# Constant products on TensorE in a metaformer block's waits, and one square root moved ahead of copies

### What does this kernel compute?

```python
# x: (T=4, B=32, N=49, C=128); weights Wq, Wk, Wv, Wp: (128, 128)
n = layernorm(x)                                  # over C
q, k, v = (lif(n @ W.T) for W in (Wq, Wk, Wv))    # 0/1 spikes
# lif, along T: h = v + (x - v) * sg; s = (h >= 1); v = h * (1 - s)
y = einsum(q, k, v) * 16 ** -0.5                  # linear attention, 8 heads, no softmax
x = x + lif(lif(y) @ Wp.T + bp)
t = layernorm(x)
gate = softmax(t @ Wg); the two largest of 8, scaled to a sum of 1
x = x + sum over the two experts of score_e * (gelu(t @ W1[e] + b1[e]) @ W2[e] + b2[e])
```

### What does the change do?

TensorE gets products of constants whose result nobody reads, all into the PSUM bank OUT_BANK. There are 16 fp32 products of 128 columns as soon as `ones` is set, and 4 more after the product with Wg. There are 8 bf16 products of 384 columns at the end of slot 15, ahead of `count_before`, and in slot 16 there are 2 ahead of `turn_kv`, 3 behind it, and 5 behind the turn of piece 0. ScalarE computes the square root for tiles 4 to 6 (`spread(0, 0)`) ahead of the first three copies of q, k and v instead of behind them.

```diff
                 if slot < 0:
+                    spread(0, 0)
                     act.wait_ge(sg_ready, 1)
                     for it in ring[slot][0][1:4]:
                         copy_item(it)
-                    spread(0, 0)
...
         def _(pe):
+            def stay_busy(n):
+                for _ in range(n):
+                    pe.matmul(PS[:, OUT_BANK, 0:128], ones[:], ones[:], start=True, stop=True)
+
+            def stay_busy_late(n):
+                pe.wait_ge(res_added, sum(at < BLOCKS for at in norm2_slot.values()))
+                for _ in range(n):
+                    pe.matmul(PS[:, OUT_BANK, 0:3 * C], identb[:], wpT[:].rearrange("p a c -> p (a c)"), start=True,
+                              stop=True)
+
+            pe.wait_ge(pools, 1)
+            stay_busy(16)
             pe.wait_ge(consts, NCONST)
             pe.wait_ge(w_in, 16 * 6)
             for i in range(4):
                 m = pe.transpose(PS[:, 0, i * 128:i * 128 + 128], wrow[:, i, :], identf[:])
             m.then_inc(w_turned, 1)
             pe.matmul(PS[:, GATE_BANK, 0:E], ones[:], Wg_s[:], start=True, stop=True).then_inc(wg_summed, 1)
+            stay_busy(4)
             pe.wait_ge(w_ready, 1)
...
+                if slot == BLOCKS:
+                    stay_busy_late(2)
                 if 1 <= slot <= BLOCKS:
                     turn_kv(slot - 1)
+                if slot == BLOCKS:
+                    stay_busy_late(3)
...
                 elif products:
                     turn_piece(0, 0, 0)
+                    stay_busy_late(5)
...
                 for k in products[-1:]:
                     piece_products(k)
+                if slot == BLOCKS - 1:
+                    stay_busy_late(8)
                 for g in gate_group(slot, 0):
                     count_before(g)
```

### Where does the old version spend its time?

One profiled execution on the slowest core, in us unless ns is written; L12 is line 12 of the kernel. 1 busy time (PEld: TensorE's weight loads), 2 busy tenths in 40 slices (PEclk: granted clock), 3 DMA queues, 4 the chain that ended last, 5 costly groups with the idle time before them and its releaser, 6 DMA issues.

```text
span 448.3 us, 9973 instructions
## 1 busy us (share of the span) xinstructions
PE 334.5 (75%) x2586; PEld 278.4 (62%) x2586; DVE 349.5 (78%) x1415; ACT 287.8 (64%) x689; POOL 236.4 (53%) x239
## 2 busy tenths in 40 slices
PE   2765768757367556354589998999999999999870
PEld 2442435424144334223379888999999899999870
DVE  5799999999999979999846566887555655589881
ACT  3576676667575584654577578666656566689761
POOL 6000000028378418665465677777777777756551
PEclk9978867667588856765589999999999999999995
DMA  5931111102221323425545433533333333926853
GB/s 147 293 111 29 18 20 18 20 22 61 49 49 39 56 62 61 124 87 156 137 131 150 137 94 108 154 88 89 91 87 86 86 86 95 327 75 188 261 154 106
DMA packets 63974, 46.52 MB, mean 104 GB/s; under 512 B 29345, under 2 KB 57033, under 8 KB 63920
## 3 DMA queue, kind: packets, MB, share of 16 engines
q1 hardware_dynamic: 55760, 32.00, 27.9%
q0 software_dynamic: 6720, 12.97, 9.4%
q10 hardware_dynamic: 1440, 0.94, 0.8%
HBM read 25.24 MB, written 19.91 MB: 101 GB/s over the span
## 4 chain that ended last, share of the span: by engine, by line
PE 49%; DVE 34%; ACT 6%; DMA 4%; issue 4%; DVEq 1%; POOL 0%; ACTq 0%; POOLq 0%; SPq 0%
PE PS L1720 20%; DVE U L1478 6%; DVE H_all L1456 6%; DVE VV L1468 5%; PE PS L1696 5%; PE PS L1704 5%; PE PS L1706 4%; PE PS L1705 4%; DVE stats L919 3%; PE PS L1566 3%; PE PS L1683 3%; ACT XN L688 2%; DMA rows_in<-by_expert 2%; DVE spikes L1490 2%; PE PS L1557 2%
## 5 line engine op out<-in xcount | busy, mean ns | idle before, releaser
L646 POOL DMA_INDIRECT by_expert<-XG,place x98 | 109.4, 1117 | 152.7 <-DVE place L1080 124.7
L631 POOL DMA_INDIRECT by_token<-osp,target x112 | 120.0, 1071 | 49.1 <-issue 48.2
L790 ACT ACTIVATE hid<-PS,b1c 128x256 f32<-128x256 f32 x224 | 89.1, 476 | 40.9 <-PE PS L1706 38.1
L1720 PE MATMUL PS<-W_s,hid 128*128 x896 | 109.1, 275 | 1.5 <-DVE osp L1264 1.5
L1720 PEld LDWEIGHTS PS<-W_s,hid 128*128 128x128 f32 x896 | 105.6, 192 | 2.4 <-issue 1.9
L1566 PE MATMUL PS<-xT,wT 128*128 128x392 f32 (+1 forms) x102 | 58.7, 704 | 1.4 <-ACT xT L699 1.4
L1264 DVE TENSOR_TENSOR osp<-PS,b2b 128x256 f32<-128x256 f32 x56 | 23.7, 423 | 45.0 <-PE PS L1720 44.3
L1704 PE MATMUL PS<-rows_high,w_high 128*128 128x256 f32 x176 | 53.4, 303 | 3.6 <-DVE rows_low L1248 2.5
L1468 DVE SCALAR_TENSOR_TENSOR VV<-H_all 128x98 f32<-128x98 f32 (+3 forms) x200 | 52.6, 282 | 1.2
L1706 PE MATMUL PS<-rows_high,w_low 128*128 128x256 f32 x176 | 49.6, 282 | 0.0
L1705 PE MATMUL PS<-rows_low,w_high 128*128 128x256 f32 x176 | 49.5, 281 | 0.0
(11 more groups left out here) (201 smaller groups left out, 562.4 us busy)
## 6 DMA issues: line engine op xcount, KB each, us to landing
rows_in<-by_expert SPq DMA_DIRECT2D x54, 130.0 KB
H_all<-by_token SPq DMA_DIRECT2D x4, 896.0 KB, 7.0
H_all<-in_L_ffn_W SPq DMA_DIRECT2D x12, 256.0 KB, 3.0
X<-in_x SPq DMA_DIRECT2D x6, 448.0 KB, 6.5
out<-X SPq DMA_DIRECT2D x6, 448.0 KB
xT<-in_L_ffn_W SPq DMA_DIRECT2D x4, 512.0 KB
by_token<-osp,target POOLq DMA_INDIRECT x112, 2.6
xT<-by_token SPq DMA_DIRECT2D x2, 896.0 KB, 11.2
```

Of the source, the lines that this page charges most:

```text
L631: pool.indirect_dma_start(by_token, bass.IndirectOffsetOnAxis(ap=target[b][:, a:a + 1], axis=0), rows_out[b][:, a, :], None, bounds_check= ...
L646: pool.indirect_dma_start(by_expert, bass.IndirectOffsetOnAxis(ap=place[g % SENDING][:, k, r:r + 1], axis=0), XG[g % SENDING][:, r, :], No ...
L790: nc.scalar.activation(hid[b][:, hb, :], PS[:, UP_BANK + hb, 0:ROWS], ACT.Gelu, bias=b1c[:, bass.ds(e * HB + hb, 1)]).then_inc(gelu_done, 1)
L1720: m = pe.matmul(PS[:, down_bank(j), a * 128:a * 128 + 128], hid[b % 2][:, hb, a * 128:a * 128 + 128], w2_rows[:, bass.ds(first * HB * C + ...
```

### How long did it take before?

| what | value |
|---|---|
| time, median of 3 runs | 452.06 us |
| the profiled execution's own time | 450.26 us |
| its span | 448.3 us |
| TensorE (PE) busy | 334.5 us, 75% |
| VectorE (DVE) busy | 349.5 us, 78% |
| ScalarE (ACT) busy | 287.8 us, 64% |
| GpSimd (POOL) busy | 236.4 us, 53% |
| mean granted clock of TensorE | 0.848 of full speed |
| chain that ended last, by engine | PE 49%, DVE 34%, ACT 6%, DMA 4%, issue 4% |

### Faster or slower?

The kernel now needs 0.99% less time.

The changed kernel took 446.48 us (median of 6 runs, 446.02 to 447.75), against 451.69 us for the kernel before (median of 6 runs, 449.96 to 657.5). The ratio is 0.9901, with a 95% interval of 0.988 to 0.9922: about 4.5 us (3.5 to 5.4), or 1%, faster. The plain medians differ by 5.2 us; the ratio is that of the fast runs, without the slow one of 657.5 us. The profiled execution took 446.02 us with a span of 443.9 us, where the one before had 448.3.

The account below looks back on a forecast made before the run. The prediction took the chain that ended last, VectorE's after the start, as the bound. Start 2.0 plus slot 16 2.4 gave 4.4 us off 451.2: 446.8 us, 8 times in 10 between 443.5 and 450.5.

Parts of the forecast that it names:

- The first term: Start, first block: with the square root ahead of the copies, VectorE's first spike step begins at about 13.7, saving 1.3 us.
- The second term: Start: constant products bring TensorE to its upper clock by the six half-block products, so the third copy comes 0.7 us earlier.
- The chain is VectorE's from there on: From the first spike step on, VectorE holds the chain, so the start's gain counts as 2.0 us.
- The third term: Slot 16: constant products fill existing waits and bring the upper clock early, saving 2.4 us around `up` of piece 0.
- The forecast's own three pieces: Slot 16: products ahead of `up` shrink 1.0 us, its first quarter comes 0.7 sooner, the 0.5 between GELUs and `up` shrinks.
- The late products don't hold up the turns: Slot 16: constant products fill waits already there; the contrary, no clock rise and turns held up, belonged to the 454 us case.
- The way to 454 us: Strongest contrary case: 16 first products over 6 us, first transposes some 2 us late, late products hold up turns; 454 us.

### Why was the prediction right, and where its sum was off?

The time was forecast at 446.8 us in a range of 443.5 to 450.5, from 451.2 less 4.4, and came out at 446.48. The main cause of the gain is that two stretches of one chain became shorter. Ahead of the first block, TensorE at 1.7 times the pace and the earlier square root brought VectorE's first spike step from 15.01 to 12.39 us. In slot 16, TensorE's upper clock took 1.73 us from the way between the last spikes and the first finished piece. With the start's two parts alone (the square root moved, and the 16 + 4 constant products) the kernel took 448.10 us, 3.0 us less by the ratio (2.0 to 3.9). With the products of slots 15 and 16 alone it took 450.69, 0.8 less (0.05 to 1.5; the medians differ by only 0.15). With all it took 446.48, 4.5 less (3.5 to 5.4). The parts add up within their intervals. How the gain splits is less sure: by the times two thirds are the start's, by the marks in the two traces (1.88 us ahead at the last spikes, 3.61 at the first finished piece) about half.

- **The first term, the square root, 1.3 us: right.** The prediction said that the first step waits for a norm that stands behind the third copy. With nothing but the square root moved, the step came at 13.71, 1.30 us earlier. The kernel took 449.23 us, 1.6 less by the medians and 2.3 by the ratio (1.6 to 3.1), which is more than this mark explains.
- **The second term, a third copy 0.7 us earlier: right in kind, mis-sized.** It measured 1.3 us (12.30 against 13.60 for its end). The half-block products themselves gave 0.84 of it: from the start of the first to the start of the third copy it took 1.82 us and not 2.66. The other 0.47 I had not counted: the turn of the first four tiles, which stands ahead of them, also ran faster (0.66 us against 1.12), so the products began at 10.05 and not at 10.52. With the start's products alone and the old place of the square root, the step came at 13.70, 1.31 us earlier. The start thus measured 2.62 us and not 2.0.
- **"The chain is VectorE's from there on", so that all of it arrives: not quite.** By the last spikes 0.7 of the 2.62 us were gone in the trace. The traces of all seven changed kernels (this one and the six of the experiments) lose 0.2 to 0.8 us there against the trace before, even the one in which only slots 15 and 16 were changed and which had gained nothing at the start: it was 0.22 us behind. So some 0.2 of the loss probably belongs to the one execution that was profiled before. Whether the rest is the change's was not settled; from slice 4 on the clock goes up and down at other moments in each execution.
- **The third term, slot 16, 2.4 us: mis-sized, it measured 1.73.** The first `up` began 0.77 us earlier counted from the last spikes (1.0 forecast), its first quarter was done 0.52 sooner (0.7 forecast), table load and GELUs gained 0.10, and the 0.5 between the GELUs and the second `up`, which TensorE had filled with other products at the lower clock, shrank by 0.42; the second `up` took 0.08 longer. These sum to 1.73. The forecast's own three pieces, 1.0, 0.7 and at most 0.5, came to little more than 2.2, so its 2.4 was high already. The mechanism stood in the prediction: behind the fast `up` it is ScalarE that holds up the second one. It is shown by the kernel in which ScalarE had loaded the table of GELU beforehand: TensorE's wait of 1.16 us ahead of the second `up` vanished, the way from the last spikes to the first finished piece shrank by the same 1.16 us, and the kernel took 445.17 us.
- **The late products don't hold up the turns: right**, for those of slots 15 and 16. The way to 454 us, on which the 16 first products last over 6 us and put off the first turns by some 2 us, was real in kind and small. In the execution of the start's parts alone the 16 products took 6.55 us and cost 0.25 us at the first step; in the changed kernel's trace they took 5.71 and cost nothing. The first turn was put off by 0.9 us there (7.46 against 6.57 in the kernel before) and not by 2.
- **What the prediction didn't have:** the trace before lost 0.9 us near 390 us, where TensorE waited for the rows of a piece, and the trace after lost nothing there. That wait was 0, 0.3, 0.6 and 1.7 us in the traces of the other kernels, without order in how early they were. So it looks like a difference between executions and not like an effect of the change, which is not shown, as no kernel was profiled twice. It flatters the comparison of the two profiles (4.4 us between the spans), where the leads before that point differ by only 3.55 us.

With a start that was too small by 0.6, a loss of 0.7 on the way that was put at nothing, and a slot 16 that was too large by 0.7, the sum of 4.4 us comes to 3.6 in the traces, the lead that the pieces had. The runs gained about 4.5 (3.5 to 5.4). Where the other 0.9 comes from is not settled; between the two traces about as much came from that wait near 390 us. The stretches and their mechanism were forecast rightly; that the time came within 0.3 us of the forecast is partly luck.

### What carries over to other kernels?

Here constant products paid where TensorE was about to stand on the chain after a spell of waits, and only as far as they ended before the work that they came ahead of was ready; count the gain up to the next engine that takes over the chain, and not by the busy time that they save. When a stretch gets faster, look at what now ends the wait ahead of the next long product: here it was a table load of 1.28 us that could be done in an idle spell, which took 1.16 us more off the chain. Where two waits stand one behind the other on a chain, each can be measured alone, and a difference of 1 us between two single traces should be followed through several marks before it is given to the change.

### What did the runs show of the hardware?

The granted clock of the profile's windows doesn't tell the pace at the very start. It reads 1.00 from 0 to 19 us in the kernel before, and yet the first turns took 1.12 us for four tiles and six half-block products 4.81 us; with the constant products ahead of them it reads 1.00 too, and they took 0.66 us and 2.8 (three times 0.93), both 1.7 times as fast. In slot 16 the turns of keys and values took 1.03 us where the column read 0.50 (the kernel without the 8 products of slot 15) and 0.62 where it read 1.00 (the changed kernel), again a factor of 1.7. So the durations say that TensorE began at its lower level, 1.2 GHz, and that the constant products brought it to 2.4 GHz. The Trainium skill ("TensorE: Matmul & The Clock Gate", Part 1, "What's actually happening") says that the throttled state is the default and that activity releases it; by that rule the pace at the start should be the low one, and the durations agree, the column doesn't.

How long the same products take at the start varied more than I had thought: 5.31, 5.71 (twice), 5.95 and 6.55 us for the 16 in five traces, each of another kernel but with the same products at the start. The same section of the skill says that the point of the change varies from run to run with where the work happens to fall; the spread of the five traces agrees with that, though the column doesn't show the point itself. A fixed number of such products therefore didn't fit its wait in every one of them.

A load of ScalarE's table took 1.28 us, and the first GELU began 1.30 us after the load had begun (220.32 and 221.62). The Trainium skill ("ScalarE: Activation LUTs", "What ACT_TABLE_LOAD costs") has about 1,283 ns for the load, which agrees, and about 1,380 ns more to drain the engine, which no trace here shows. Later in the changed kernel such a load stands between two operations of a ScalarE that doesn't wait:

```profile
234.18 0.38 ACT L771 ACTIVATE H_all<-PS 128x256 f32<-128x256 f32 x1 [0.32 <-PE PS L1712]
234.58 1.28 ACT L790 ACT_TABLE_LOAD   x1
235.88 0.47 ACT L790 ACTIVATE hid<-PS,b1c 128x256 f32<-128x256 f32 x1
```

From the end of the one to the start of the other it is 1.32 us (234.56 to 235.88), and here the measurement decides: the load's 1.28 us and next to nothing more. The 1.16 us that loading ahead gained don't measure the load, since TensorE's own products ended the wait after that.
